# Smaller groups in the middle stage of a graph-attention and mixture-of-experts kernel, and drains on GpSimd

## What was changed

The middle stage works in groups of 2, then eleven of 4, then 3 tiles. Its three input loads come in chunks of 8 tiles instead of by group, and those of the first chunk are issued at the end of the edge stage. The sums have three buffers of 4 tiles instead of two of 7. The steps for the choice of experts are cut into single instructions, laid at five places in each round between the large ones, at most one step of a group at each place; the matrices of the counts are bf16. GpSimd drains after each group's scatters and after each expert tile. In the experts the gathers run four tiles ahead instead of three, the first four are issued before the wait on the second half of the weights, and ScalarE issues those weights instead of SyncE. The core of the diff:

```diff
@@ edges: SyncE, at its end, ahead of the wait for the last stores
             walk(sp, 0, LAST + 7, body, period=8, head=1, tail=7)
+            load_own(sp, a, g, 0, g.own_in)
+            load_x1(sp, a, g, 0, g.x1_in)
+            load_xb(sp, a, g, 0, g.xb_in)
@@ sizes
-SIZES = (7, 7, 7, 7, 7, 7, 4, 3)
+SIZES = (2,) + (4,) * 11 + (3,)
+CHUNK = 8
+AHEAD = 6
+SUMS, YS_KEPT = 3, 4
-TURN_AT = turns_after(lambda i: MIX_AT[LAST[i]] + 3)
-CHOOSE_AT = tuple(TURN_AT[LAST[i]] + 3 for i in range(GROUPS))
-PLACE_AT = tuple(c + 1 for c in CHOOSE_AT)
-ROUNDS = PLACE_AT[-1] + 1
+TURN_AT = turns_after(lambda i: MIX_AT[LAST[i]] + 2)
+GAPS = 5
+PICKS, SPOTS = 16, 3
+SPOT_FROM = PICKS + 2
+CHOOSE_AT = choose_from()
+ROUNDS = CHOOSE_AT[-1] + -(-(SPOT_FROM + SPOTS) // GAPS)
@@ post: VectorE, the places between the large operations
+            def between(r, k):
+                for i in range(GROUPS):
...
+                    step = GAPS * (r - CHOOSE_AT[i]) + k
+                    if 0 <= step < PICKS:
+                        choose(i, step)
+                    if SPOT_FROM <= step < SPOT_FROM + SPOTS:
+                        spot(i, step - SPOT_FROM)
...
             for r in range(ROUNDS):
                 if r < NT:
                     msg_of(r)
+                between(r, 0)
                 for n in due(MIX_AT, r):
                     yg_of(n)
+                between(r, 1)
                 if r < NT:
                     fix_of(r)
+                between(r, 2)
                 for n in due(MIX_AT, r):
                     x2_of(n)
+                between(r, 3)
                 if 0 <= r - Y_LAG < NT:
                     y_of(r - Y_LAG)
-                for i in range(GROUPS):
...
-                    if r == CHOOSE_AT[i]:
-                        choose(i)
-                    if r == PLACE_AT[i]:
-                        place(i)
+                between(r, 4)
@@ post: GpSimd
             for i in range(GROUPS):
-                pool.wait_ge(place_ok, i + 1)
+                pool.wait_ge(spotted, SPOTS * (i + 1))
                 for n in range(FIRST[i], LAST[i] + 1):
                     for k in two:
...
+                pool.drain()
             pool.wait_ge(placed, 32 * NT)
@@ experts: SyncE
-            for n in range(6):
+            for n in range(4):
                 load(Step(0, n, YS))
-                if n < 4:
-                    load_gb(Step(0, n, YS))
+            for n in range(4):
+                load_gb(Step(0, n, YS))
             sp.dma_start(b2[:], ...)
-            for e in range(E // 2, E):
-                load_w(sp, a, g, e)
+            for n in range(4, 6):
+                load(Step(0, n, YS))
@@ experts: GpSimd
-            for n in range(3):
+            for e in range(E // 2):
+                pool.wait_ge(g.w_in[e], 32)
+                pool.sem_inc(w_ready, 1)
+            for n in range(4):
                 gather(Step(0, n, YS))
-            for e in range(E):
+            for e in range(E // 2, E):
                 pool.wait_ge(g.w_in[e], 32)
                 pool.sem_inc(w_ready, 1)
...
             def body(t):
-                gather(t + 3)
+                gather(t + 4)
                 add(t)
+                pool.drain()
@@ experts: ScalarE
+            act.wait_ge(to_ok, 4)
+            for e in range(E // 2, E):
+                load_w(act, a, g, e)
             walk(act, 0, MT - 1, h_of, period=YS)
```

More of the change, by code:

```diff
@@ L816 @@
 GMAX = max(SIZES)
+CHUNK = 8
+CHUNKS = -(-NT // CHUNK)
 Y_LAG = 2
+AHEAD = 6
+SUMS, YS_KEPT = 3, 4
 def group_of(n):
@@ L840, with choose_from, in_chunk, chunk_end @@
 MIX_AT = turns_after(lambda i: LAST[i] + Y_LAG + 2)
-TURN_AT = turns_after(lambda i: MIX_AT[LAST[i]] + 3)
-CHOOSE_AT = tuple(TURN_AT[LAST[i]] + 3 for i in range(GROUPS))
-PLACE_AT = tuple(c + 1 for c in CHOOSE_AT)
-ROUNDS = PLACE_AT[-1] + 1
+TURN_AT = turns_after(lambda i: MIX_AT[LAST[i]] + 2)
+GAPS = 5
+PICKS, SPOTS = 16, 3
+SPOT_FROM = PICKS + 2
+def choose_from():
+    at = []
+    for i in range(GROUPS):
+        at.append(max(TURN_AT[LAST[i]] + 3, at[-1] + 4 if at else 0))
+    return tuple(at)
+CHOOSE_AT = choose_from()
+ROUNDS = CHOOSE_AT[-1] + -(-(SPOT_FROM + SPOTS) // GAPS)
 def due(at, i):
     return [n for n in range(NT) if at[n] == i]
+def in_chunk(c):
+    return min(CHUNK, NT - c * CHUNK)
+def chunk_end(c):
+    return c * CHUNK + in_chunk(c) - 1
+def chunk_of(g, c, k):
+    at = E // 2 * KD * H + k * CHUNK * D
+    weights = g.w2e if c % 2 else g.w1e
+    return weights[:, at:at + CHUNK * D].rearrange("p (t d) -> p t d", d=D)
+def load_own(eng, a, g, c, sem):
+    n = in_chunk(c)
+    for h in range(HEADS):
+        eng.dma_start(chunk_of(g, c, 0)[h * WIN:(h + 1) * WIN, 0:n, :].rearrange("n t (w d) -> n (t w) d", d=HD),
+                      rows(a["kvtab"], c * CHUNK * P, n * P)[:, D + h * HD:D + (h + 1) * HD]
+                      .rearrange("(w n) d -> n w d", n=WIN)).then_inc(sem, 16)
+def load_x1(eng, a, g, c, sem):
+    n = in_chunk(c)
+    eng.dma_start(chunk_of(g, c, 1)[:, 0:n, :],
+                  rows(a["xx"], c * CHUNK * P, n * P)[:, 0:D].rearrange("(t p) d -> p t d", p=P)).then_inc(sem, 16)
+def load_xb(eng, a, g, c, sem):
+    n = in_chunk(c)
+    eng.dma_start(chunk_of(g, c, 2)[:, 0:n, :],
+                  rows(a["xx"], c * CHUNK * P, n * P)[:, D:2 * D].rearrange("(t p) d -> p t d", p=P)).then_inc(sem, 16)
 def load_w(eng, a, g, e):
@@ L862, in post @@
     two, three = range(2), range(3)
-    st = [sb(f"st{i}", [P, GMAX, WPT, VW]) for i in two]
+    st = [sb(f"st{i}", [P, GMAX, WPT, VW]) for i in range(SUMS)]
     none = [sb(f"none{i}", [P, GMAX, WPT], I32) for i in two]
@@ L868, in post @@
     mT = [sb(f"mT{i}", [P, KD, P]) for i in two]
[L869 to L872, removed]
+    y = [sb(f"y{i}", [P, GMAX, D]) for i in range(YS_KEPT)]
+    own, x1, xb = ([chunk_of(g, c, k) for c in two] for k in three)
+    xn = [w[:, E // 2 * KD * H + 3 * CHUNK * D:][:, 0:GMAX * D].rearrange("p (t d) -> p t d", d=D) for w in (g.w1e, g.w2e)]
     xT = [sb(f"xT{i}", [P, KD, P]) for i in two]
@@ L877, in post @@
     lg, lg2, eq, key = (sb(x, [P, GMAX, E]) for x in ("lg", "lg2", "eq", "key"))
-    off, sel = sb("off", [P, GMAX, E]), sb("sel", [P, GMAX, E])
-    h1, h2, both = ([sb(f"{x}{i}", [P, GMAX, E]) for i in two] for x in ("h1", "h2", "both"))
+    off, sel = sb("off", [P, GMAX, E]), sb("sel", [P, 2, GMAX, E])
+    hot = [sb(f"hot{i}", [P, 2, GMAX, E]) for i in two]
+    both = [sb(f"both{i}", [P, GMAX, E], BF16) for i in two]
     top1, top2, best = (sb(x, [P, GMAX]) for x in ("top1", "top2", "best"))
-    posf = sb("posf", [P, GMAX, 2])
-    pos = sb("pos", [P, NT, 2], I32)
+    pos = sb("pos", [P, 2, NT], I32)
     line = sb("line", [P, NT, 2, 2])
-    ran = [sb(f"ran{i}", [P, E]) for i in two]
+    ran = [sb(f"ran{i}", [P, E], BF16) for i in two]
     more = sb("more", [P, E])
+    tri, ones = sb("tri", [P, P], BF16), sb("ones", [P, P], BF16)
     rev8, ecap = sb("rev8", [P, E]), sb("ecap", [P, E])
@@ L898, in post, with sums_so_far @@
     pin = ps("pin", [P, 4 * P])
-    st_in, x1_in, xb_in, own_in, xn_out = ([sem(f"{x}{i}") for i in two] for x in ("st_in", "x1_in", "xb_in", "own_in", "xn_out"))
-    x2_out = [sem(f"x2_out{i}") for i in three]
+    st_in = [sem(f"st_in{i}") for i in range(SUMS)]
+    own_in, x1_in, xb_in = [g.own_in, sem("own_in1")], [g.x1_in, sem("x1_in1")], [g.xb_in, sem("xb_in1")]
+    xn_out = [sem(f"xn_out{i}") for i in two]
+    x2_out = [sem(f"x2_out{i}") for i in range(YS_KEPT)]
     consts, chain, seen = sem("consts"), sem("chain"), sem("seen")
     msg_ok, fix_ok, pm_ok, mT_ok, po_ok, y_ok, ssq1_ok = (sem(x) for x in ("msg_ok", "fix_ok", "pm_ok", "mT_ok", "po_ok", "y_ok", "ssq1_ok"))
+    den_ok, mean_ok, rs1_ok, scale_ok, sd3_ok = (sem(x) for x in ("den_ok", "mean_ok", "rs1_ok", "scale_ok", "sd3_ok"))
     sd1_ok, yg_ok, x2_ok, ssq2_ok, sd2_ok = (sem(x) for x in ("sd1_ok", "yg_ok", "x2_ok", "ssq2_ok", "sd2_ok"))
     nms_ok, xn_ok, px_ok, xT_ok, pl_ok = (sem(x) for x in ("nms_ok", "xn_ok", "px_ok", "xT_ok", "pl_ok"))
-    lg_ok, both_ok, pin_ok, off_ok, ran_ok = (sem(x) for x in ("lg_ok", "both_ok", "pin_ok", "off_ok", "ran_ok"))
-    place_ok, placed, cnt_ok, ends_ok, turned = (sem(x) for x in ("place_ok", "placed", "cnt_ok", "ends_ok", "turned"))
+    picked, spotted, pin_ok = sem("picked"), sem("spotted"), sem("pin_ok")
+    placed, cnt_ok, ends_ok, turned = (sem(x) for x in ("placed", "cnt_ok", "ends_ok", "turned"))
     def span(i):
         return slice(FIRST[i], LAST[i] + 1)
-    def so_far(i, parity):
-        return sum(SIZES[k] for k in range(i + 1) if k % 2 == parity)
+    def sums_so_far(i):
+        return sum(SIZES[k] for k in range(i + 1) if k % SUMS == i % SUMS)
     with s.block() as block:
@@ L919, in load_sums @@
                 i, j = group_of(n), slot_in(n)
-                if i >= 2:
-                    wait(sp, msg_ok, FIRST[i - 2] + j + 1)
+                if i >= SUMS:
```

(212 more changed lines are left out.)

46 lines of the change are left out of this document (18 added, 28 removed).

## The computation

```python
x = x + gnn(layernorm(x), edge_index, edge_type)      # 4 heads of 64; segment softmax over each node's edges
    # msgs = where(degree > 0, sum of w * V[src], V);  out = msgs @ Wo + bo
    # gnn = layernorm(out + layernorm(x)) * gamma + beta
x = x + ffn(layernorm(x))
    # logits = xt @ Wr + br;  top 2 of softmax(logits), weights normalised to 1
    # xn = layernorm(xt);  for each expert: h = gelu((xn * ln_g + ln_b) @ W1 + b1);  y = h @ W2 + b2
    # out = sum of the two chosen experts' y by their weights
```

## The kernel as it stood

| what | value |
|---|---|
| time, median of three runs (lowest to highest) | 2660.77 us (2659.26 to 2661.11) |
| the profiled execution: its time / its span | 2659.46 us / 2657.7 us |
| TensorE, VectorE, ScalarE, GpSimd busy, share of the span | 78%, 59%, 44%, 55% |
| from 1560 to 1600 us (middle stage): TensorE, VectorE, ScalarE busy | 21.77, 23.63, 25.70 of 40 us |
| the same stretch: granted clock, DMA share | 0.82, 0.97 |
| from 1600 to 1640 us: granted clock, DMA share | 0.73, 0.95 |
| from 1680 to 1720 us: TensorE, VectorE, ScalarE busy | 33.91, 30.36, 29.21 of 40 us |
| from 1680 to 1720 us: granted clock, DMA share | 0.83, 0.76 |
| from 1760 to 1800 us: VectorE busy, DMA share | 14.05 of 40 us, 0.13 |
| from 1880 to 2640 us (experts): TensorE busy, granted clock | 739.85 of 760 us, 1.00 |
| one scatter into the slots on GpSimd (L1145), and the issue gap ahead of it | 0.97 us, 0.30 us |
| one gather and one add to the output on GpSimd in the experts (L1353, L1367), mean | 0.97 us, 2.35 us |

### One profiled run, no edit

How to read it: one execution, slowest core, us unless ns; L and a number is a source line. 1 busy time by engine, 2 the same in 40 slices (tenths; PEclk the granted TensorE clock), 3 DMA queues, 4 the chain that set the end, 5 groups by cost and what they waited for, 6 DMA issues and landing times. The chain is left out here.

```text
span 2657.7 us, 79730 instructions
## 1 busy us (share of the span) xinstructions
PE 2084.6 (78%) x23420; PEld 1688.5 (64%) x23421; DVE 1560.0 (59%) x4620; ACT 1173.2 (44%) x4600; POOL 1466.7 (55%) x1414
## 2 busy tenths in 40 slices
PE   2886777777777777777777456762999999999997
PEld 1553555555565555565556335552888888888886
DVE  5442788888888888888888545641333333333332
ACT  0553555555555555555555346531333333233332
POOL 2333777777777777777777202471344444444443
PEclk7998899999999999999999777756999999999999
DMA  4777999999999999999999699634222222222221
GB/s 119 248 252 235 286 302 299 300 300 299 299 301 298 300 300 299 299 300 299 300 300 299 164 227 230 139 77 153 32 36 37 37 34 35 37 36 35 34 36 29
DMA packets 489352, 507.71 MB, mean 191 GB/s; under 512 B 135575, under 2 KB 407704, under 8 KB 489142
## 3 DMA queue, kind: packets, MB, share of 16 engines
q0 software_dynamic: 102208, 286.18, 36.7%
q1 hardware_dynamic: 381814, 212.25, 28.5%
q10 hardware_dynamic: 5248, 8.39, 1.0%
HBM read 406.00 MB, written 100.60 MB: 191 GB/s over the span
## 5 line engine op out<-in xcount | busy, mean ns | idle before, releaser
L639 POOL DMA_INDIRECT edges_kv<-kvtab,g_idx x980 | 937.2, 956 | 315.7 <-issue 227.1
L1450 ACT ACTIVATE experts_hT<-experts_ph,experts_gb 128x128 f32<-128x128 f32 x840 | 239.4, 367 | 569.2 <-PE experts_ph L1472 569.2
L1367 POOL DMA_INDIRECT out<-experts_y,experts_to x105 | 246.8, 2350 | 413.8 <-DVE experts_y L1413 409.1
L1472 PE MATMUL experts_ph<-experts_xT,experts_w1t 128*128 128x128 f32 x3360 | 396.7, 277 | 0.0
L1472 PEld LDWEIGHTS experts_ph<-experts_xT,experts_w1t 128*128 128x128 f32 x3360 | 388.1, 194 | 0.1
L709 ACT ACTIVATE edges_prT<-edges_ppT 128x512 f32<-128x512 f32 x245 | 146.3, 597 | 539.1 <-PE edges_ppT L784 472.7
L1483 PE MATMUL experts_py<-g_w2e,experts_hT 128*128 x1680 | 380.1, 379 | 0.8 <-issue 0.8
L717 ACT ACTIVATE edges_pr<-edges_psc,edges_nm 128x128 f32<-128x128 f32 x980 | 346.2, 365 | 9.6 <-DVE edges_nm L662 9.6
L749 PE MATMUL edges_prel<-edges_oh,g_relp 64*128 64x256 bf16 x1470 | 125.0, 275 | 283.9 <-DVE edges_oh L653 283.9
L1483 PEld LDWEIGHTS experts_py<-g_w2e,experts_hT 128*128 128x128 f32 x1680 | 311.2, 190 | 39.1 <-issue 1.2
L689 DVE TENSOR_TENSOR edges_kT<-edges_pk,edges_rt 128x512 f32<-128x512 f32 x490 | 315.8, 686 | 25.7 <-PE edges_pk L762 7.8
(11 more groups left out here) (193 smaller groups left out, 2826.9 us busy)
## 6 DMA issues: line engine op xcount, KB each, us to landing
edges_q<-qtab SPq DMA_DIRECT2D x980, 64.0 KB
acctab<-edges_acc SPq DMA_DIRECT2D x245, 130.0 KB
edges_dt<-dts SPq DMA_DIRECT2D x245, 64.0 KB
edges_kv<-kvtab,g_idx POOLq DMA_INDIRECT x980
xx<-nodes_xo SPq DMA_DIRECT2D x49, 256.0 KB, 2.2
kvtab<-nodes_kv SPq DMA_DIRECT2D x49, 256.0 KB, 2.6
qtab<-nodes_qo SPq DMA_DIRECT2D x49, 256.0 KB, 2.8
g_w1e<-xx SPq DMA_DIRECT2D x12, 896.0 KB
```

Of the source, the lines that this page charges most:

```text
L639: pool.indirect_dma_start(out=kv[n % 8][:, i, :], out_offset=None, in_=a["kvtab"], in_offset=bass.IndirectOffsetOnAxis(ap=g.idx[:, 4 * n + ...
L1367: pool.indirect_dma_start(out=a["out"], out_offset=bass.IndirectOffsetOnAxis(ap=to[t.slot][:, 0:1], axis=0), in_=y[t.slot][:], in_offset=N ...
L1450: last = act.activation(hT[b][:, m, :], ph[b][j][:, m % 4, :], ACT.Gelu, bias=gb[t.slot % 4][:, 2 * KD + m:2 * KD + m + 1])
L1472: last = nc.tensor.matmul(ph[b][j][:, m % 4, :], w1t[b][:, c * H + m * P:c * H + (m + 1) * P], xT[b][:, c, :], start=(c == 0), stop=(c == ...
```

## On the chip

The kernel now needs 2.3% less time.

The changed kernel takes 2598.14 us (median of four runs, 2596.29 to 2605.57) against 2660.94 us: ratio 0.9768, 95% interval 0.9746 to 0.979, or 62.8 us faster. The profiled execution took 2599.5 us with a span of 2597.8 us.

| stretch, us | before | after | difference |
|---|---|---|---|
| to the end of the last scatter on GpSimd | 1802.85 | 1798.76 | -4.1 |
| from there to the first load of the experts | 12.45 | 4.57 | -7.9 |
| from there to the first layer of the fourth expert tile | 53.62 | 39.86 | -13.8 |
| 101 tiles, to the first layer of the last | 763.67 | 735.89 | -27.8 |
| from there to the end of the last add | 15.05 | 15.09 | 0.0 |

A forecast was written before the change was run, and what follows sets the result against it. The prediction took DMA and added VectorE operations to bound the middle stage's gain, and TensorE at full clock the steady experts. Middle stage 45 us, experts' start 12 and steady experts 25 sum to 82 us, giving 2579 us, range 2545 to 2620.

The forecast's parts named there:

- its term of the sum: Middle stage: smaller groups, early loads and steps mostly laid into VectorE's gaps were taken to save 45 us.
- the other two terms: Start of the experts, 12 us from four gathers ahead of the weights wait; steady experts, about 25 us over some 100 tiles.
- This step: Steady experts: a gather one tile further ahead has 7 us of slack, so about 25 us go over some 100 tiles.
- GpSimd keeps pace: Middle stage: a group's eight scatters take about 10 us against four rounds of more than 3 us each.
- where the forecast had 7.6: End of the middle stage: only the last group's six scatters, 7.6 us, were to trail VectorE.
- its 15 us at the start: Start of the middle stage: a first group of two tiles and early loads take perhaps 15 us off.
- issuing without rest: Middle stage before the change: GpSimd idles 134.6 us before its first scatters, then issues without rest until 1802.85 us.
- late as the forecast feared: Start of the experts: ScalarE, now issuing the weights' second half, is late for its first tile; 12 us taken as gain.
- The risk that was named: Experts: drains of about 4.5 us each would make GpSimd set 8.4 us a tile, about 2690 us in total.
- the forecast could hide up to 3.4 us: Experts: GpSimd is held 3.9 us of 7.31 us per tile, so a drain of up to 3.4 us is hidden.

## Afterwards

### Why the prediction was right in its direction and 19 us too low

The forecast was 2579 us and the kernel took 2598.14 us, 62.8 us faster where 82 were expected. In the traces the middle stage gave 33 us less than its term of the sum; the other two terms gave 4.6 us more, and 6.4 us came at the end of the kernel, from where the forecast took nothing. That these made up for a third of the miss was luck.

**The main cause is the distance of the gathers in the experts.** The forecast took 25 us from gathers that run four tiles ahead instead of three. The 101 steady tiles got 27.8 us shorter. Put alone into the kernel before, with nothing else of the change, the longer distance took 33.6 us off, left TensorE busy for 710.00 of 710 us, and brought a tile to 7.25 us. This step was right: before, TensorE waited for a gather at every second tile, 48 times and 19.8 us in all, 0.4 us each, because on GpSimd a gather stands behind the add of the tile before. The drains have no part in it: without the drain per tile the 101 tiles took 736.16 us against 735.89.

**The middle stage was mis-sized: 45 us forecast, 12.0 measured**, 4.1 at the last scatter, which is within what traces of the same code differ, and 7.9 in the gap behind it. Two steps failed. The first was "GpSimd keeps pace": the forecast set 10 us of scatters per group against four rounds of over 3 us. Already in the kernel before, the positions of seven tiles came 18.2 us apart late in the stage (ready at 1730.7, 1749.0 and 1767.2 us), which is 2.6 us a round. At the end of the changed stage VectorE hands over a group about every 8 us (positions ready at 1722.1, 1730.3, 1738.2 and 1745.8 us), so that 10.2 us of scatters fall behind even without a drain: with the drains after the scatters left out, the last one still ended 19.4 us after VectorE, where the forecast had 7.6.

The second was the drains there. The forecast weighed a drain only in the experts; after the scatters GpSimd is the last engine, and a drain delays the end of the stage wherever the next group is already chosen. Without these drains GpSimd's "issue" time fell by 47.5 us, its waits for positions grew by 24.0 us (113.5 to 137.5), and the last scatter ended 22.4 us sooner. The gap behind it grew by 7.8 us, and the kernel took 17.8 us less.

VectorE did end its part 35.9 us sooner, as the small groups and the steps laid in gaps were thought to allow, but the stage doesn't end with VectorE. The early loads, from which the forecast took part of its 15 us at the start, show little: the waits for the sums fell only from 70.6 to 65.8 us, and GpSimd began the stage at 1512.56 us against 1506.92, behind a barrier at which it waited 27.3 us against 23.4. It began at 1512.0 us or later in every traced kernel with the changed middle stage; what of the change delays it wasn't tried. The forecast also read GpSimd as issuing without rest once it had begun, but of its 171.2 us of waits for positions 36.6 came after the first.

How long a drain holds GpSimd goes with the DMA's load. Busy time of the changed kernel in two stretches (length, then TensorE, its weight loads, VectorE, ScalarE, GpSimd; clock, DMA share, GB/s):

```profile
1640.00:1680.00 40.00, 20.90 (x122) 16.71 (x122) 20.95 (x116) 21.75 (x70) 11.47 (x13) 0.76 1.13 227
...
1760.00:1800.00 40.00, 0.00 (x0) 0.00 (x0) 0.00 (x0) 0.00 (x0) 23.53 (x25) 0.50 0.02 1
```

and GpSimd's timeline across one drain in each:

```profile
1664.31 0.99 POOL L1231 DMA_INDIRECT slots<-post_line,post_pos  x1 [0.30 <-issue]
1675.93 0.97 POOL L1231 DMA_INDIRECT slots<-post_line,post_pos  x1 [10.63 <-issue]
...
1761.88 0.97 POOL L1231 DMA_INDIRECT slots<-post_line,post_pos  x1 [0.30 <-issue]
1765.30 0.96 POOL L1231 DMA_INDIRECT slots<-post_line,post_pos  x1 [2.45 <-issue]
```

10.63 us with the DMA busy, 2.45 us with it idle. The drain itself has no row, but the trace holds the times at which the scatters raised their semaphore as they landed. In ten of the changed kernel's twelve gaps between groups the next group's first scatter starts 1.09 to 1.10 us after the last such raise (1675.93 us after one at 1674.84, 1765.30 after one at 1764.20); in the other two the next group was chosen later than that. So the drain waits until the scatters have landed. The Trainium skill (Perfetto Trace Analysis, "DMA Instruction — SWDGE (GPSIMD)") says that the end of a DMA issued by GpSimd in the profile is the end of making its descriptors and not of moving the data; the trace agrees: the group whose last scatter ends in its row at 1762.85 us raised its semaphore for the last time at 1764.20 us.

**The start of the experts came out near the forecast**, 13.8 us against 12. Counted from the first load, TensorE began the first layers of the first four tiles at 9.44, 20.76, 31.34 and 39.86 us, against 14.96, 20.45, 43.76 and 53.62 us before. So the gain is in the third and fourth tile, behind the fourth gather, which no longer waits for the second half of the weights. ScalarE was late as the forecast feared, with its first work at 1826.70 us behind the issue of the weights, and the first tile's second layer began 27.57 us after the first load against 24.03. A run with this start undone was 16 us slower, but it also moved two loads behind the weights, so it doesn't tell how much the gathers gave.

**Not in the forecast: the gaps at the end of the last two stages got shorter.** With drains behind the scatters the gap at the end of the middle stage is 4.57 us and without them 12.34 us; with a drain after each expert tile the gap at the end of the kernel is 3.63 us and without 9.99 us. This gave 7.9 and 6.4 us.

The risk that was named, a drain that makes GpSimd set the pace of the experts, didn't come true, but by little. From an add to the next gather GpSimd stood 3.33 us (median of 100), against 0.30 us without that drain; the forecast could hide up to 3.4 us. Between 1900 and 2560 us its waits for VectorE's results, 311.6 us where the drain was left out, were down to 16.1 us. The forecast had no measured drain to go by, so that it just fit was luck.

### What to carry to other kernels

A gather that waits for the work of an earlier tile shows as a small wait that returns every tile or two; one more tile of distance removed it here, where a buffer was free, with nothing else changed. Finishing one engine's part of a stage sooner is worth only what the engine that ends the stage can follow, so compare the rate of hand-over at the end of the stage, where rounds are short, with that engine's own rate. A drain on GpSimd belongs where GpSimd has slack: there it shortens the gap at the end of the stage. Where GpSimd ends the stage and has work ready, the drain delays it, here by more than the gap gave back.

### What the runs showed of the hardware

The gap between GpSimd's last indirect DMA and what follows the stage's end is 12.3 to 12.9 us behind the 98 scatters in the three traced kernels without drains there, and 4.6 to 5.2 us in the three with them. Behind the experts' 210 gathers and adds it is 9.9 to 10.1 us without drains and 3.6 us with them, although the last four adds had none. So most of this time can be paid early and hidden; what it consists of isn't shown.

In the changed kernel's experts VectorE stops once in every twelve tiles, as the loop turns, six times for 3.7 to 4.2 us, and TensorE then waits, 2.9 us in all. From its timeline:

```profile
2007.84 1.23 DVE L1481 TENSOR_SCALAR experts_w1t<-g_w1e 128x2048 f32 x1 [4.24 <-issue]
...
2010.54 0.44 PE L1561 MATMUL experts_px<-g_ident,experts_xs 128*128 128x128 f32 x2 [0.71 <-DVE experts_xT L1489]
```

The kernel before with only the longer distance, whose TensorE had no idle time from 1890 to 2600 us, did its 101 tiles in 4.1 us less than the changed kernel. The stop isn't the drains': it stands six times in the kernel without the drains after the scatters and in the one without the drain per tile too. In the changed kernel each of the six stops has a transfer of the profile's instruction queue in it (at 2004.4 us in the one shown), while the kernel before and the one with only the longer distance have none on the queue that carries them between 2023 and 2585 us. That points to the loop's code being loaded anew at each turn; no run tried it.
